# Feature-major inputs and output laid out outside of the launch, no transposes on TensorE, x in a ring of three blocks

### Which function is being tuned?

```python
def lstm(x, h0, Wx, Wh, b):                 # Wx, Wh: 512 x 2048
    xz = einsum('ntd,dk->ntk', x, Wx) + b
    def step(h, c, xz_t):
        ai, af, ao, ag = split(xz_t + h @ Wh, 4, axis=1)
        c = sigmoid(af) * c + sigmoid(ai) * tanh(ag)
        return sigmoid(ao) * tanh(c), c
    ...                                     # scan over the 128 steps, c starts at 0
def rnn(x, h0, Wx, Wh, b):                  # Wx, Wh: 512 x 512
    xw = einsum('ntd,dh->nth', x, Wx) + b
    ...                                     # h = tanh(xw_t + h @ Wh), scan over the 128 steps
x = x + lstm(x, cond_1024, ...)             # x: 64 x 128 x 512
x = x + rnn(x, cond_1024, ...)              # the output
```

### What was edited?

The host permutes x into blocks of [partition, chunk, step and sequence], permutes h0 and the biases the same way, and turns the output back. The identity matrix that GpSimd made, all `turn_x` and `turn_out` groups on TensorE, the biases' and h0's transposes, and ScalarE's copies `read_out` and `xT` from PSUM are gone; ScalarE takes the high part of x from SBUF. x of a block is loaded by one DMA of 512 KB straight into `xT`, a ring of XB = 3; the output leaves by one DMA per block from one of two `outT` tiles. Both high parts of the next x stand at the end of step 0 on ScalarE, and both low parts at the start of step 1 on VectorE; before, one half of each stood a step earlier (ScalarE: at the end of step 3; VectorE: at the start of step 0).

```diff
-            def load_x(parity, halves):
-                for tb, rows in enumerate(halves):
-                    sp.dma_start(x_rows[parity][tb * N:(tb + 1) * N, :, :].rearrange("p j d -> p (j d)"),
-                                 rows).then_inc(x_loaded[parity], 16)
+            def load_x(b):
+                if b >= XB:
+
+                    sp.wait_ge(y_ready, BT * (b - XB + 1))
+                sp.dma_start(xT[b % XB][:, :, :].rearrange("p c q -> p (c q)"), x[b]).then_inc(x_loaded[b % XB], 16)
...
+            def store_out(b):
+                sp.wait_ge(out_summed, BT * (b + 1))
+                sp.dma_start(out[b], outT[b % 2][:, :, :].rearrange("p c q -> p (c q)")).then_inc(out_stored[b % 2], 16)
...
-            nc.gpsimd.memset(ident[:, :], 0.0).then_inc(ident_zeroed, 1)
-            pool.wait_ge(ident_zeroed, 1)
-            nc.gpsimd.affine_select(out=ident[:, :], in_=ident[:, :], compare_op=ALU.not_equal, fill=1.0,
-                                    base=0, pattern=[[-1, P]], channel_multiplier=1).then_inc(ident_ready, 1)
...
-            act.dma_start(h0_rows[:, :], h0).then_inc(h0_loaded, 16)
+            act.dma_start(h0T[:, :, :].rearrange("p c n -> p (c n)"), h0).then_inc(h0_loaded, 16)
...
-            def read_x(b, parity, j):
+            def hi_of_x(b, half):
 
                 act.wait_ge(x_scaled, b + 1)
-                act.wait_ge(x_turned, 2 * b + j + 1)
-                nc.scalar.activation(xT[parity][:, j, :, :], ps_turn[:, :, :], ACT.Copy)
-                nc.scalar.activation(x_parts[0][:, j, :, :], ps_turn[:, :, :], ACT.Copy,
+                if b >= 1 and half == 0:
+
+                    act.wait_ge(proj_done, products_of_x(b))
+                cs = slice(2 * half, 2 * half + 2)
+                nc.scalar.activation(x_parts[0][:, cs, :], xT[b % XB][:, cs, :], ACT.Copy,
                                      scale=scale_x[:, :]).then_inc(x_hi_ready, 1)
...
                     if s == 0 and k.next_x and k.rnn:
-                        read_x(k.b + 1, 1 - k.parity, 1)
-                    if s == BT - 1 and k.load_x and not k.prologue:
-                        read_x(k.b + 2, k.parity, 0)
+                        hi_of_x(k.b + 1, 0)
+                        hi_of_x(k.b + 1, 1)
...
-            def rnn_out(s, parity):
-
-                j, tb, q = place(s)
-                nc.vector.tensor_tensor(outT[:, j, :, tb * N:(tb + 1) * N], y1[parity][:, q, :, :],
+            def rnn_out(r, s, parity):
+
+                q = place(s)
+                if r % BT == 0 and r >= 2 * BT:
+
+                    dve.wait_ge(out_stored[parity], 16 * (r // (2 * BT)))
+                nc.vector.tensor_tensor(outT[parity][:, :, q * N:(q + 1) * N], y1[parity][:, q, :, :],
                                         as_chunks(rnn_h), ALU.add).then_inc(out_summed, 1)
...
-                    if s < 2 and k.next_x and k.rnn:
-                        lo_of_x(k.b + 1, 1 - k.parity, s)
+                    if s == 1 and k.next_x and k.rnn:
+                        lo_of_x(k.b + 1, 0)
+                        lo_of_x(k.b + 1, 1)
...
-            dve.wait_ge(h0_turned, 1)
-            nc.vector.tensor_reduce(part_max["h0"][:, :], ps_h0, AX_XY, ALU.max,
+            dve.wait_ge(h0_loaded, 16)
+            nc.vector.tensor_reduce(part_max["h0"][:, :], h0T[:, :, :], AX_XY, ALU.max,
                                     apply_absolute_value=True).then_inc(w_part_maxed, 1)
...
-            def turn_x(b, parity, half, j):
-
-                if j == 0:
-                    pe.wait_ge(x_loaded[parity], 32 * half + 32)
-                for c in range(C):
-                    last = nc.tensor.transpose(ps_turn[:, c, :], x_rows[parity][:, j, c * P:(c + 1) * P],
-                                               ident[:, :])
-                last.then_inc(x_turned, 1)
-
-            def turn_out(b, j):
-
-
-                pe.wait_ge(out_summed, BT * b + 3 + j)
-                for c in range(C):
-                    last = nc.tensor.transpose(ps_turn[:, c, :], outT[:, j, c, :], ident[:, :])
-                last.then_inc(out_turned, 1)
-
...
-                        turn_out(k.b - 2, 0)
...
-                        turn_x(k.b + 1, 1 - k.parity, k.half + k.parity, 1)
...
-                        turn_out(k.b - 2, 1)
...
-                        turn_x(k.b + 2, k.parity, k.half + 1, 0)
...
+    def by_block(a):
+        return np.asarray(a).reshape(N, NB, BT, C, P).transpose(1, 4, 3, 2, 0).reshape(NB, P, C * BT * N)
...
+    return rows_of_out(result.results[0]["out"])
```

More of the change, by code:

```diff
@@ L22 @@
 NB = T // BT
-J = 2
 W = C * N
+XB = 3
 HIDDEN_SCALE = 2.0 ** 14
@@ L40, with __init__ @@
 class Block:
-    def __init__(self, b, parity, half, known=None):
-        self.b, self.parity, self.half = b, parity, half
-        k = self.known = known if known is not None else 2
+    def __init__(self, b):
+        self.b, self.parity = b, b % 2
+        k = b
         self.lstm = k >= 0
@@ L84, in known_block, with products_of_x @@
 def known_block(b):
-    return Block(b, b % 2, b // 2, known=b)
+    return Block(b)
+def products_of_x(b):
+    return M0 * b + C * max(0, b - 2)
 def place(s):
-    s = s % BT
-    j, tb = s % J, s // J
-    return j, tb, J * j + tb
+    return s % BT
 def run_blocks(emit):
@@ L98, in run_blocks, with build @@
         emit(known_block(b))
-def build(nc, x, h0, Wx0, Wh0, b0, Wx1, Wh1, b1, out):
+def build(nc, x, h0, Wx0, Wh0, Wx1, Wh1, biases, out):
     with ExitStack() as ctx:
@@ L139, in build @@
         rxz = from_arena(C * BT * N).rearrange("p (m q) -> p m q", m=C)
-        outT = from_arena(J * D * 1).rearrange("p (j c q) -> p j c q", j=J, c=C)
-        out_rows = from_arena(J * D).rearrange("p (j d) -> p j d", j=J)
+        outT = [from_arena(BT * W).rearrange("p (c q) -> p c q", c=C) for _ in range(2)]
         assert used[0] <= 2 * C * G * D
[L145 to L149, removed]
+        xT = [sb(f"xT{i}", [P, C, BT * N]) for i in range(XB)]
+        x_parts = [sb(f"x_{part}", [P, C, BT * N], F16) for part in ("hi", "lo")]
+        h0T = sb("h0T", [P, C, N])
         bias = sb("bias", [P, M0 + C])
-        ident = sb("ident", [P, P])
         z_lo_ig, z_ig = sb("z_lo_ig", [P, 2 * C, N]), sb("z_ig", [P, 2 * C, N])
@@ L197, in build @@
         ps_proj = [psum(f"ps_proj{i}", [P, 512]) for i in range(2)]
-        ps_turn = psum("ps_turn", [P, C, P])
         prologue_banks = ps_proj + [ps_fo[:, half * C:(half + 1) * C, :, :].rearrange("p m v n -> p (m v n)")
                                     for half in range(2)]
-        ps_h0 = ps_rnn[:, :, 0, :]
-        ps_bias = ps_ig[:, 0, 0, 0:M0 + C]
         PIECES_TO = {"wx0": G, "wh0": 2 * G, "wx1": 2 * G + C, "wh1": 2 * G + 2 * C}
@@ L210, in build @@
         h0_loaded = sem("h0_loaded")
[L211 to L215, removed]
+        bias_loaded = sem("bias_loaded")
+        x_loaded = [sem(f"x_loaded{i}") for i in range(XB)]
+        out_stored = [sem(f"out_stored{i}") for i in range(2)]
         w_part_maxed = sem("w_part_maxed")
@@ L222, in build @@
         w_lo_ready = sem("w_lo_ready")
-        h0_turned = sem("h0_turned")
         h0_hi_ready, h0_lo_ready = sem("h0_hi_ready"), sem("h0_lo_ready")
@@ L230, in build @@
         y_unscaled = sem("y_unscaled")
-        x_turned = sem("x_turned")
         x_hi_ready = sem("x_hi_ready")
@@ L247, in build @@
         out_summed = sem("out_summed")
-        out_turned = sem("out_turned")
-        out_copied = sem("out_copied")
         STAGE = {"wx0": stage_wx0, "wh0": stage_wh0, "wx1": stage_wx1, "wh1": stage_wh1}
@@ L276, in last_bank @@
             return ps_proj[s % 2][:, 0:C * N].rearrange("p (m n) -> p m n", m=C)
[L278 to L283, removed]
         block = ctx.enter_context(nc.Block())
@@ L299, in load_weights @@
                                  ).then_inc(w_loaded[name][n], 16)
[L301 to L306, removed]
+            def store_out(b):
+                sp.wait_ge(out_summed, BT * (b + 1))
+                sp.dma_start(out[b], outT[b % 2][:, :, :].rearrange("p c q -> p (c q)")).then_inc(out_stored[b % 2], 16)
+            load_x(0)
             load_weights("wx0")
[L309 to L312, removed]
+            sp.dma_start(bias[:, :], biases).then_inc(bias_loaded, 16)
             load_weights("wh0")
             def blocks(k):
-                loads = both_halves(sp, x, k.b + 2) if k.load_x else []
-                stores = both_halves(sp, out, k.b - 2) if k.out else []
                 if k.load_x:
[L320 to L323, removed]
+                    load_x(k.b + 2)
                 if k.prologue:
@@ L329, in blocks, with max_of_x @@
                 if k.out:
-                    sp.wait_ge(out_copied, 2 * k.b - 2)
-                    store_out(stores)
+                    store_out(k.b - 2)
             run_blocks(blocks)
             for b in (NB - 2, NB - 1):
-                sp.wait_ge(out_copied, 2 * b + 2)
-                store_out(both_halves(sp, out, b))
```

(156 more changed lines are left out.)

### What does the profiler show before the change?

One profiled execution on the slowest core, in us unless ns is written; L12 is line 12 of the kernel. 1 busy time (PEld: TensorE's weight loads), 2 busy tenths in 40 slices (PEclk: granted clock), 3 DMA queues, 4 the chain that ended last, 5 costly groups with the idle time before them and its releaser, 6 DMA issues.

```text
span 1826.9 us, 63063 instructions
## 1 busy us (share of the span) xinstructions
PE 1775.2 (97%) x28821; PEld 1681.6 (92%) x28821; DVE 1215.8 (67%) x2695; ACT 819.4 (45%) x1761; POOL 19.3 (1%) x45
## 2 busy tenths in 40 slices
PE   3899999999999999999999999999999999999997
PEld 2789999999999999999999999999999999999996
DVE  5876666666666666666666666666666666666656
ACT  3544444444444444444444444444444444444443
POOL 0100000000000000000000000000000000000000
PEclk9999999999999999999999999999999999999999
DMA  6200000000000000000000000000000000010001
GB/s 210 71 13 2 25 25 25 25 19 9 25 25 25 25 8 20 25 25 25 25 2 25 25 25 25 25 3 25 25 26 25 25 2 25 25 25 14 14 2 37
DMA packets 15907, 48.23 MB, mean 26 GB/s; under 512 B 2244, under 2 KB 2264, under 8 KB 15640
## 3 DMA queue, kind: packets, MB, share of 16 engines
q1 hardware_dynamic: 15560, 44.06, 8.3%
q10 hardware_dynamic: 80, 0.13, 0.0%
HBM read 27.40 MB, written 16.78 MB: 24 GB/s over the span
## 4 chain that ended last, share of the span: by engine, by line
PE 92%; DVE 6%; issue 1%; ACT 1%; POOL 0%; DVEq 0%; POOLq 0%; ACTq 0%
PE ps_proj L847 43%; PE ps_ig L858 9%; PE ps_fo L858 9%; PE ps_ig L859 5%; PE ps_fo L859 5%; PE ps_rnn L858 5%; PE ps_ig L862 3%; PE ps_fo L862 3%; PE ps_rnn L859 2%; PE ps_ig L861 2%; PE ps_fo L861 2%; PE ps_rnn L862 2%; PE ps_turn L879 2%; PE ps_turn L870 1%; PE ps_rnn L861 1%
## 5 line engine op out<-in xcount | busy, mean ns | idle before, releaser
L847 PE MATMUL ps_proj<-x_hi,wx_hi 128*128 128x256 f16 x2016 | 550.7, 273 | 10.0 <-DVE wx_lo L593 9.2
L847 PE MATMUL ps_proj<-x_lo,wx_hi 128*128 128x256 f16 x2016 | 550.7, 273 | 0.0
L847 PE MATMUL ps_proj<-x_hi,wx_lo 128*128 128x256 f16 x2016 | 550.7, 273 | 0.0
L858 PE MATMUL ps_ig<-h_parts,wh_hi 128*128 128x128 f16 x3072 | 356.8, 221 | 5.1 <-DVE wh_lo L593 3.4
L858 PE MATMUL ps_fo<-h_parts,wh_hi 128*128 128x128 f16 x3072 | 354.6, 220 | 0.0
L859 PE MATMUL ps_ig<-h_parts,wh_lo 128*128 128x64 f16 x3072 | 353.0, 193 | 0.0
L859 PE MATMUL ps_fo<-h_parts,wh_lo 128*128 128x64 f16 x3072 | 351.1, 193 | 0.0
L858 PEld LDWEIGHTS ps_ig<-h_parts,wh_hi 128*128 128x128 f16 x3072 | 288.6, 98 | 6.4 <-issue 3.6
L858 PEld LDWEIGHTS ps_fo<-h_parts,wh_hi 128*128 128x128 f16 x3072 | 287.6, 98 | 0.0
L859 PEld LDWEIGHTS ps_ig<-h_parts,wh_lo 128*128 128x128 f16 x3072 | 275.1, 98 | 0.0
L859 PEld LDWEIGHTS ps_fo<-h_parts,wh_lo 128*128 128x128 f16 x3072 | 274.1, 98 | 0.0
(11 more groups left out here) (128 smaller groups left out, 3657.6 us busy)
## 6 DMA issues: line engine op xcount, KB each, us to landing
x_rows<-in_x SPq DMA_DIRECT2D x64, 256.0 KB, 4.1
out<-arena SPq DMA_DIRECT2D x64, 256.0 KB
arena<-in_Wx SPq DMA_DIRECT2D x5, 1024.0 KB, 10.4
arena<-in_Wh SPq DMA_DIRECT2D x5, 1024.0 KB, 14.2
h_rows<-in_h ACTq DMA_DIRECT2D x1, 128.0 KB, 2.5
bias_rows<-in_b SPq DMA_DIRECT2D x3, 2.0 KB
bias_rows<-in_b SPq DMA_DIRECT2D x1, 4.0 KB
```

Source lines behind the costliest of these rows:

```text
L847: last = nc.tensor.matmul(result, weights[w][:, k, columns:columns + P], moving(v, k), start=(n == 0), stop=(n == len(terms) - 1))
L858: nc.tensor.matmul(whole, hi, both, start=(k == 0), stop=False)
```

### How long did it take before?

| | kernel before |
|---|---|
| the time, median of 3 | 1827.1 us |
| the profiled execution: its own time, its span | 1828.81 us, 1826.9 us |
| busy in the span: TensorE products, weight loads | 1775.2 us (97%), 1681.6 us (92%) |
| busy in the span: VectorE, ScalarE, GpSimd | 1215.8 us (67%), 819.4 us (45%), 19.3 us (1%) |
| TensorE busy from 500 to 900 us, granted clock there | 400.00 of 400.00 us, 1.00 |
| the chain that ended last: TensorE, VectorE | 92%, 6% of the span |
| step 0 of one block: second half of the LSTM state written by VectorE | starts at 508.38 us, takes 0.42 us |
| first reduction over the partitions on GpSimd (of h0's maximum) | starts at 18.79 us |

### What was expected?

TensorE was taken to bound the kernel from the second block on, so removed transposes save their full time: 1827.1 - 53 (blocks) - 1.6 (end) - 5 (start) = 1767.5 us; predicted 1768 us, between 1763 and 1774.

### Faster or slower?

Change in run time: -3.2%.

The kernel with the change takes 1768.76 us, the median of 4 runs (1768.45 to 1769.07), against 1826.98 us: a ratio of 0.9681, 95% interval 0.9664 to 0.9698, or 58.2 us less.

The account below looks back on a forecast made before the run.

Parts of the forecast that it names:

- three terms: Whole kernel: savings of 53 us in the blocks, 1.6 us at the end and 5 us at the start.
- the blocks: TensorE without about 60 transpose groups of x and 60 of the output: 120 x 0.44 = 53 us less, 1.76 us a block.
- the start: Before the first blocks: 4 us less from GpSimd's waits without the identity, 1 us from a group of x between first products.
- The price: On TensorE in the chain: a group of four transposes costs 0.44 us; the overlapping 273 ns of a single one aren't the price.
- the bound: From the second block on TensorE bounds the kernel, its products filling 400.00 of 400.00 us in the middle of the span.
- Nothing new should bind: After the change no other limit appears: the state keeps 1.2 us of slack in step 0, loads and stores most of a block.
- The sum: Whole kernel: 1827.1 - 53 - 1.6 - 5 = 1767.5 us, with 1.76 us saved in each block for four transpose groups.
- The strongest way to a slower kernel: Step 1's two low parts of x and new store waits delay the state over 3.0 us a block; at 3.2, about 1833 us.
- The end: End of the span: the last transpose group (0.97 us) and ScalarE's copy after it go, about 1.6 us with both.
- the loads and stores stay hidden: DMA in every block: loads and stores keep their bytes and have most of a block of time, so they shouldn't bind.

### Why was the prediction right, and where it was right by luck?

Predicted were 1768 us, between 1763 and 1774; measured were 1768.76. The total is right, but by luck: of its three terms the blocks gave about 10 us less than counted and the start about 10 us more, and these cancelled.

**The main cause: transposes off TensorE's queue.** The prediction said that TensorE bounds the kernel from the second block on, and that a group of four transposes holds it for 0.44 us. The price holds, and the bound holds but for one wait in each block, of which the next paragraph tells. Unused transposes alone, put back into the changed kernel in 117 of their places, raised it from 1768.76 to 1809.08 us, 40.3 of the 58.2 us; most of the rest came from the start. Pricing a group by the chain was the right choice: the record of a single transpose says 273 ns, and four of them would be 1.1 us, but with TensorE's queue full a transpose cost 0.11 us, a quarter of the group's 0.44. The Trainium skill, "TensorE: Matmul & The Clock Gate", Part 4 (PE-mode transpose), gives about 275 ns for a 128x128 bf16 transpose in one kernel's context. The record here, of float32 ones, is about the same, and it isn't their price.

**"Nothing new should bind" was the step that failed.** The sum had 1.76 us for each block, 53 us in all; a block gave 1.40 us (55.16 to 53.76), 40.8 us over the part of the span where it can be read. The prediction did look for slack, but only for that of the LSTM state, 1.2 us, which was never used up. It didn't look at the two PSUM banks, `ps_proj`, into which TensorE writes its input products chunk by chunk and which ScalarE empties. The change put both low parts of x, 1.42 us, to the front of VectorE's step 1; the sum of the forget and output gates (`z_fo`) came later; ScalarE, which works in program order, waited for it with a finished chunk unread behind the gate; and TensorE's fourth chunk had no bank and started 0.37 us late (494.18 us against 493.81). With the parts of x back in their old places the kernel took 1758.63 us. With the parts left together and only ScalarE's second reading moved ahead of the gate, it took 1757.29 us. In both a block takes 53.40 us, which is 55.16 less 1.76. So two different ways of removing the wait both give back the 10 to 11 us that the sum had counted. It also fits that the 117 groups of transposes put back cost 40.3 us and not 117 x 0.44 = 51.5: by the forecast made ahead of that run, 41.5 us, the first 0.36 us in each block only fill TensorE's wait. The banks' slack could have been read before: in step 1 ScalarE gave the second one back at 519.97 us, and TensorE's fourth chunk was due at 520.51, so 0.54 us were left, less than a second low part takes (0.7 us).

**The strongest way to a slower kernel**, in the prediction, was the two low parts side by side, with the new waits on stores. The first half of it was the right place: they did delay the step, but by 0.7 us, of which a block lost 0.36 us through the bank, not by over 3.0 us through the state. Its figure of 1833 us doesn't follow from its own terms: a delay of 3.2 us less the slack of 1.2 us makes 2.0 us in each of 30 blocks, which on top of the 1767.5 us of the sum is about 1828 us, hardly slower than before.

**The start was mis-sized.** The prediction gave it 5 us: 4 for GpSimd's waits, 1 for a group of transposes between the first products. It gave 14.9 us. GpSimd's first reduction moved from 18.79 to 5.84 us, because neither of its waits (7.30 and 7.65 us in the chain) was left. With the identity made again and used by nothing, both waits came back (10.62 and 9.12 us) and the kernel took 1783.13 us, 14.4 us more. So the identity itself brought both; the transposes of h0 that waited for it aren't needed for the second. VectorE's prologue is one long queue behind that first reduction, and kept the gain: GpSimd's last reduction for the LSTM's weights moved by 12.4 us (55.38 to 42.94), and VectorE's first sum of the gates by 14.8 us (69.14 to 54.32). The 2.4 us between the two are the group of x with ScalarE's copies between the first products, for which 1 us had been counted: with the identity made again, but without that group, the way from the one to the other is 11.4 us, as with the change, against 13.8 us before. The Trainium skill, "GPSIMD Engine Reference", 2.1 Instruction dispatch, says that the first call of a freshly loaded GpSimd kernel pays about 6 us for loading code, with no instruction of its own in the profile. The waits here look alike, idle time with no instruction ("issue"), but at 7.6 to 10.6 us of GpSimd's own idle time each they are longer, and no row shows that code was loaded in them.

**The end** was forecast at 1.6 us and gave 2.3: the time from VectorE's last state to the end of the span went from 6.1 to 3.8 us. That the loads and stores stay hidden held: with the larger transfers and the ring in place, TensorE was busy for 1600.00 us from 100 to 1700 us once the bank's wait was taken away.

### What carries over to other kernels?

When work comes off the engine that bounds a kernel, the slack of every resource that it waits for can shrink: check the buffers that another engine gives back as well as the data dependence, and ask which instruction stands ahead of the one that gives them back. A reader of PSUM that stands in program order behind an instruction waiting for a third engine is safe only while that engine is late by less than the bank's slack: with the old order of reading and one low part, nothing was lost here. And an engine with 1% of busy time may still set the start: here two short instructions on GpSimd that make a matrix, first in its queue, cost 14.4 us when they alone were put back.

### What did the runs show of the hardware that was not expected?

Making the identity is not dear by itself. In the kernel with 117 groups of transposes put back for nobody's use, the identity is made on GpSimd at 145 us, between two reductions:

```profile
144.57 0.27 POOL L345 MEMSET ident<- 128x128 f32 x1
145.00 0.29 POOL L347 TENSOR_SCALAR_AFFINE_SELECT ident<-ident 128x128 f32<-128x128 f32 x1 [0.16 <-POOL ident L345]
206.01 0.36 POOL L322 PARTITION_ALL_REDUCE x_max<-x_max_rows  x1 [60.72 <-DVE x_max_rows L552]
```

It starts 0.43 us after the zeroing began, where as GpSimd's first work it waited 10.62 us, and the next reduction starts at 206.01 us, right behind VectorE's maximum (204.69 us, 1.21 us long). So the price isn't that of the instruction; it came with its place at the very start, ahead of the first reduction. With a reduction first, as in the kernel with the change, the reduction starts at 5.84 us, 0.1 us after its input; a wait of up to 5.41 us before it could be hidden in the wait for that input. The runs don't tell whether the order counts or the moment, for at 145 us the loads of the weights, which fill DMA in the first 20 us (386 GB/s from 12 to 22 us in the kernel before), are long over. What GpSimd does in these waits, and whether a later one was hidden between 145 and 206 us, no row shows; it stays open.
